# Half-size scan loads, four weight buffers, and a denser interleaving of weight preparation with the first sublayer

**Profiler page.** How to read it: one execution, slowest core, us unless ns; L and a number is a source line. 1 busy time by engine, 2 the same in 40 slices (tenths; PEclk the granted TensorE clock), 3 DMA queues, 4 the chain that set the end, 5 groups by cost and what they waited for, 6 DMA issues and landing times.

```text
span 8189.3 us, 63816 instructions; the slowest of 8 cores (8137.9 to 8189.3 us)
## 1 busy us (share of the span) xinstructions
PE 4336.2 (53%) x21256; PEld 1877.0 (23%) x21256; DVE 2088.9 (26%) x2823; ACT 1926.8 (24%) x3336; POOL 156.6 (2%) x232
## 2 busy tenths in 40 slices
PE   0365223015564658635546677455646586356566
PEld 0121111002222223312222233122222233122222
DVE  1311122124441011134430020244410111344400
ACT  1232110003331031223330054033310312233300
POOL 1000011100000000000000000000000000000000
PEclk9888666557777879767778888777778787677788
DMA  5533333230113221130122233401132211211132
GB/s 107 138 85 95 87 104 105 73 115 31 39 36 103 82 85 52 52 103 31 39 71 94 84 104 101 162 31 39 33 107 82 84 40 60 100 39 37 44 112 85
DMA packets 426565, 629.36 MB, mean 77 GB/s; under 512 B 195714, under 2 KB 296194, under 8 KB 418051
## 3 DMA queue, kind: packets, MB, share of 16 engines
q1 hardware_dynamic: 399012, 545.56, 20.7%
q0 software_dynamic: 27232, 79.71, 4.2%
HBM read 478.37 MB, written 163.58 MB: 78 GB/s over the span
## 4 chain that ended last, share of the span: by engine, by line
PE 45%; DMA 23%; ACT 11%; DVE 10%; issue 7%; SPq 3%; ACTq 0%; DVEq 0%; POOL 0%; POOLq 0%
PE psA L804 7%; PE psC L914 7%; PE psB L804 6%; PE psD L914 5%; DMA hiTb<-hiT_s 5%; DMA xring<-xscr_a 5%; DMA winb<-win_s 4%; DMA wtern<-W 4%; ACT hB L836 3%; SPq L255 3%; ACT hstage L870 2%; PE psA L606 2%; PE psT L300 2%; PE psA L958 2%; PE psB L958 1%
## 5 line engine op out<-in xcount | busy, mean ns | idle before, releaser
L914 PE MATMUL psC<-t2b,hiTb 128*128 128x512 bf16 x2048 | 571.5, 448 | 626.9 <-DMA hiTb<-hiT_s 626.9
L300 PE MATMUL psT<-identt,xib 128*128 128x128 bf16 x256 | 37.4, 300 | 1390.6 <-DVE xib L788 1390.6
L804 PE MATMUL psA<-t1b,xiT 128*128 128x512 bf16 x2048 | 590.6, 440 | 57.3 <-ACT xiT L791 57.2
L823 DVE TENSOR_REDUCE colA<-hB 128x1 f32<-128x4096 f32 x64 | 282.9, 4420 | 1031.6 <-ACT hB L811 1031.6
L804 PE MATMUL psB<-t1b,xiT 128*128 128x512 bf16 x2048 | 516.6, 398 | 0.0
L914 PE MATMUL psD<-t2b,hiTb 128*128 128x512 bf16 x2048 | 453.1, 379 | 0.0
L914 PEld LDWEIGHTS psC<-t2b,hiTb 128*128 128x128 bf16 x2048 | 224.0, 112 | 961.3 <-issue 803.6
L606 PE MATMUL psA<-xlnTa,winb 128*128 128x512 bf16 (+1 forms) x960 | 227.7, 385 | 247.7 <-SPq L597 224.1
L922 DVE SCALAR_TENSOR_TENSOR oring<-psC,ws_pp,xring 128x512 f32<-128x512 f32 x64 | 48.0, 750 | 1210.9 <-PE psC L918 1210.9
L300 PEld LDWEIGHTS psT<-identt,xib 128*128 128x128 bf16 x256 | 22.2, 126 | 1401.2 <-issue 1401.2
L300 PE MATMUL psT<-identt,ternb 128*128 128x128 bf16 x256 | 36.4, 294 | 574.5 <-DVE ternb L487 574.5
(11 more groups left out here) (185 smaller groups left out, 6345.7 us busy)
## 6 DMA issues: line engine op xcount, KB each, us to landing
xring<-xscr_a SPq DMA_DIRECT2D x192, 512.0 KB, 3.9
hiT_s<-hstage SPq DMA_DIRECT2D x512, 128.0 KB, 1.9
hiTb<-hiT_s SPq DMA_DIRECT2D x64, 1024.0 KB, 6.2
xring<-x_in SPq DMA_DIRECT2D x64, 512.0 KB, 4.4
p_wscan<-W SPq DMA_DIRECT2D x64, 512.0 KB, 4.2
wtern<-W POOLq DMA_DIRECT2D x64, 512.0 KB, 4.7
xscr_a<-oring SPq DMA_DIRECT2D x64, 512.0 KB, 2.9
t1b<-t_s SPq DMA_DIRECT2D x16, 2048.0 KB, 18.0
```

The costliest lines, as they stand in the source:

```text
L300: (lambda e, b=b, j=j, ps=ps: e.matmul(ps[:, (b - j) * 128:(b - j + 1) * 128], src_fn(b), identt[:], start=True, stop=True)),
L804: P.op("tensor", (lambda e, dcc=dcc, hc2=hc2, ps=ps: e.matmul(ps[:, 0:512], xiT[:, dcc * 128:(dcc + 1) * 128], t1b[:, dcc * H + hc2 * 512: ...
L823: h1 = P.op("vector", lambda e, pA=pA, hs=hs: e.reduce_max(pA, hs, AX, apply_absolute_value=True), deps=gel, fence=True)
L914: P.op("tensor", (lambda e, hcc=hcc, eh=eh, ps=ps, slh=slh: e.matmul(ps[:, 0:512], hiTb[:, slh * H + hcc * 128: slh * H + (hcc + 1) * 128] ...
```

**Timings so far.**

| | before |
|---|---|
| time, median of 2 runs | 8254.59 us (8193.57 to 8315.62) |
| profiled execution, its time | 8190.82 us |
| its span, slowest core (core 3) | 8189.3 us |
| spans of the 8 cores | 8137.9 to 8189.3 us |
| granted TensorE clock, mean of each core | 0.767 to 0.771 |
| PE busy | 4336.2 us (53%) |
| DVE busy | 2088.9 us (26%) |
| ACT busy | 1926.8 us (24%) |
| POOL busy | 156.6 us (2%) |

**Computes.**

```python
# x: (16, 2048, 1024) float32
x = x + attn_a(layernorm(x))   # W_in -> depthwise causal conv (3) -> q, k, v; v = k*v;
                               # depthwise causal conv (4); y = q*v; W_out
x = x + ffn(layernorm(x))      # bitlinear(1024->4096), exact gelu, bitlinear(4096->1024)
x = x + attn_b(layernorm(x))   # single-head causal attention of width 1024
x = x + ffn(layernorm(x))      # same FFN weights

def bitlinear(x, W, b):
    w_scale = clip(mean(abs(W)), EPS, None)
    Wq = clip(round(W / w_scale), -1, 1) * w_scale        # ternary weights
    x_scale = clip(max(abs(x), axis=-1), EPS, None)
    xq = clip(round(x * (127 / x_scale)), -128, 127) * (x_scale / 127)
    return einsum('bnd,hd->bnh', xq, Wq) + b
```

**Change tried.** Scan loads are [128, 512] float32, where they were [128, 1024], so there are 128 of them for W1 and W2 together, where there were 64. The hooks pop more pieces: 4 after a layernorm tile (was 2), 3 within a window (was 2), 5 before a W_out tile (was 3). The ternary pieces of W1 and W2 alternate in L2, and L3 is empty. With hooks, the W_in product has four weight buffers, where it had two. The first gate names only the identity, the causal mask and the constants.

```diff
-    prep_done = [l_bin, l_sw, l_sb, l_iw, l_ib, l_bqk, l_bo, l_bv, l_id, l_ca,
-                 o_ones_b, o_ones_f, o_half]
+    prep_done = [l_id, l_ca, o_ones_b, o_ones_f, o_half]
...
-                ld = dma("sync", wscan[:, par * 1024:(par + 1) * 1024], src, deps=gd)
+                ld = dma("sync", wscan[:, par * 512:(par + 1) * 512], src, deps=gd)
                 rs = P.op("vector", (lambda e: e.reduce_sum(scol[:, scol_c:scol_c + 1],
-                          wscan[:, par * 1024:(par + 1) * 1024], AX, apply_absolute_value=True)),
+                          wscan[:, par * 512:(par + 1) * 512], AX, apply_absolute_value=True)),
...
-        s1_sl = [mk_scan_init(st_s1, accv)] + [mk_scan(W1v[:, a:a + 1, :], a % 2, st_s1, accv, 0)
-                                               for a in range(H // 128)]
-        s2_sl = [mk_scan_init(st_s2, accv2)] + [mk_scan(W2v[:, a:a + 1, d0 * 1024:(d0 + 1) * 1024],
-                                                        (a * 4 + d0) % 2, st_s2, accv2, 1)
-                                                for a in range(D // 128) for d0 in range(4)]
+        s1_sl = [mk_scan_init(st_s1, accv)] + [mk_scan(W1v[:, a:a + 1, d0 * 512:(d0 + 1) * 512],
+                                                       (a * 2 + d0) % 2, st_s1, accv, 0)
+                                               for a in range(H // 128) for d0 in range(2)]
+        s2_sl = [mk_scan_init(st_s2, accv2)] + [mk_scan(W2v[:, a:a + 1, d0 * 512:(d0 + 1) * 512],
+                                                        (a * 8 + d0) % 2, st_s2, accv2, 1)
+                                                for a in range(D // 128) for d0 in range(8)]
...
-        L2 = ([mk_tail(st_s1, accv, ws1_pp, ws1i_pp, "ws1i", H * D)] + tern1 +
-              [mk_tail(st_s2, accv2, ws2_pp, ws2i_pp, "ws2i", H * D),
+        t12 = []
+        a1, a2 = list(tern1), list(tern2)
+        while a1 or a2:
+            if a1:
+                t12.append(a1.pop(0))
+            if a2:
+                t12.append(a2.pop(0))
+        L2 = ([mk_tail(st_s1, accv, ws1_pp, ws1i_pp, "ws1i", H * D),
+               mk_tail(st_s2, accv2, ws2_pp, ws2i_pp, "ws2i", H * D),
                mk_bw("bw1", "ws1i", b1w_row, b1_row, l_b1r),
-               mk_bw("bw2", "ws2i", b2w_row, b2_row, l_b2r)])
-        L3 = tern2
+               mk_bw("bw2", "ws2i", b2w_row, b2_row, l_b2r)] + t12)
+        L3 = []
...
             if hook:
-                hook(2)
+                hook(4)
...
         WGv = 1 if hooks else 4
+        NWB = 4 if hooks else 2
...
-             rsb("winb", [128, 2 * WGv * D], BF16) as winb, \
+             rsb("winb", [128, NWB * WGv * D], BF16) as winb, \
...
-            win_prev = [None, None]
+            win_prev = [None] * NWB
...
                     if hkw and c % 4 == 0:
-                        hkw(2)
+                        hkw(3)
...
-                    wb = (c // WG) % 2
+                    wb = (c // WG) % NWB
...
                 if hky:
-                    hky(3)
+                    hky(5)
...
-                with nc.sbuf_tensor("p2_wscan", [128, 2 * 1024], F32) as p_wscan, \
+                with nc.sbuf_tensor("p2_wscan", [128, 2 * 512], F32) as p_wscan, \
```

**After the run.** Run time went up by 1.2%.

The changed kernel takes 8311.53 us (median of 12 runs, 8258.15 to 8393.7); the kernel before takes 8207.86 us beside it (median of 11 runs, 8179.36 to 8315.62). The ratio of the two is 1.0115, 95% interval 1.0081 to 1.0148: slower by about 94 us (66 to 121 us of some 8190), inside the stated range. In some executions of either kernel the cores of one die, or of both, show a lower granted clock and take longer; the ratio compares the executions without this, so it is not the ratio of the two medians.

What follows compares the result with a forecast made beforehand. In the first sublayer of the first sequence, in-order transfers were taken to set the pace, with PE mostly idle. Terms -16 + 95 + 15 - 15 = +79 us on 8191; forecast 8285 us, range 8180 to 8390.

Steps and rivals of the forecast that it cites:

- The main cause: Layernorm phase: twice the pieces per tile bring 21 W_qkv blocks here, serial chains that hold the in-order tiles back; about 95 us more.
- The layernorm term: Layernorm phase, 144 us before: 21 W_qkv blocks at 10.8 us make 227 us, perhaps 250; about 95 us more.
- The chain inside a block: One load and one staging buffer make each W_qkv block serial load, transposes and store; stores 10.8 us apart at the tightest.
- The start: Start of the first sublayer: the shorter gate lets W_in copies start near 4 us, not 19.88 us; about 16 us less.
- The windows: W_in product windows: half-size scans block SyncE's queue more often in the first windows, and four buffers buy little; about +15 us.
- four buffers buy little: Windows: each weight load ends in a wait on SyncE's queue, so four weight buffers gain little; no separate size.
- the scans block the queue more often: Windows: half-size scans block SyncE's queue about once per hook, a little shorter, but more often in the first windows; +15 us.
- W_out and ternary work: Last stage: pieces stay 10.8 us each, interleaving saves none, about two more W_out tiles hide under POOL's chain; -15 us.
- The other side: Rival: added blocks overlap halved scans, layernorm grows only 20 us, four buffers save 60 us in windows; about 8120 us.

**Why the prediction was right, and where it was not.**

**The main cause was named and is shown.** The change makes the kernel 1.15% slower (interval 0.81% to 1.48%), about 94 us, because it pops twice as many pieces of weight preparation after each layernorm tile, which moves 11 of the W_qkv blocks from the windows, where they were largely hidden, to the layernorm phase, where nothing hides them. There 22 blocks (were 11) form one serial chain of load, transposes and store, and the tiles wait behind it in PE's and ACT's order. The phase grew from 138.4 to 254.6 us. With 11 blocks moved there in the kernel before and as many scans moved out, nothing else changed, it grew to 241.4 us. With the blocks back at 11 in the changed kernel it fell to 192.8 us although it then held more scans. With the scans left out and the 22 blocks kept it was still 227.7 us. That windows hide blocks is seen where all 24 stand in them: they took 610.5 us, less than with 2 blocks (685.7 us) or 13 (681.7 us).

**The layernorm term was 21 us too small.** It was put at +95 us, from 10.8 us for each of 21 blocks, perhaps 250 us in all; it measured +116 us. About 6 us of the difference lie in the phase before, which was taken as 144 us and measures 138.4 us up to the first window product. The rest is the count and the price of the blocks: the first hook of the windows pops a 22nd block ahead of the first product, and a block takes 11.6 us on average (254.6 / 22), where the term was sized by the tightest spacing seen, 10.8 us. The scans are in that: without them a block took 10.3 us.

**The chain inside a block is as described.** Two load buffers and two staging buffers for the blocks, with two weight buffers in the windows, brought the phase to 200.2 us, against 250.4 us with two weight buffers alone: the next load is then issued 0.9 us after a store, where it had waited 3.8 us for the store to land.

**The start was put at -16 us and measured -12.3 us.** The start near 4 us was too early: the shorter gate lets the W_in copies begin at 5.77 us instead of 19.88 us, 14.1 us earlier. Some 2 to 3 us more went to their first four loads, 28.8 us together where they took 25.9 us before.

**The windows: the step that was off is "four buffers buy little".** +15 us were forecast and +4.0 us measured. That the scans block the queue more often was right and sized somewhat small: with two weight buffers and all else of the change the windows took 703.1 us, 21 us more than before. Four buffers took 17 us of that back. Each load does end in a wait on SyncE's queue, but with two buffers that queue also waited for the product two blocks back before it could issue the next load.

**Why scans block the queue was left open, and it is the larger lever.** The scans of W1 and W2 take turns, and the k-th of each uses the same one of two buffers, so the second of a pair waits on SyncE's queue until the first is reduced. These waits in the windows, core 3 (us in total, times, longest), before, changed, and the changed kernel with 65 scans moved ahead of the windows:

```profile
SPq L122 <- DVE p_scol L408: 101.0, 16, 32.5
```

```profile
SPq L122 <- DVE p_scol L407: 211.0, 27, 32.4
```

```profile
SPq L122 <- DVE p_scol L407: 89.8, 9, 18.3
```

The waits of some 32 us stand between two windows, where the queue of the kernel before stood up to 27.6 us for products as well, so the sums are no loss as they stand. In the last of the three, pairs are mostly split over two hooks: two scans are issued in 0.82 us, where three took 4.25 us in the changed kernel. PE's waits for weight loads fell from 292.8 to 216.2 us (core 3, without the one wait ahead of the first product), and the windows took 75 us less with 18 such waits fewer, an estimate of 4.2 us for each. That run moved the blocks and 22 scans too; none changed the buffers alone.

**A halved scan costs more than half.** The transfers landed in 3.4 us where the full-size ones took 4.2 us, as the rows of issues say, before and then changed (size of each, median us to landing):

```profile
p_wscan<-W SPq DMA_DIRECT2D x64, 512.0 KB, 4.2
```

```profile
p_wscan<-W SPq DMA_DIRECT2D x128, 256.0 KB, 3.4
```

So 128 loads of 3.4 us, where the next of a pair has to wait for the landing, cost the queue more than 64 of 4.2 us. The Trainium skill, "DMA: Bandwidth & Descriptors", section "Anatomy of one DMA — SWDGE (gpsimd) path", puts a fixed cost of about 2.0 us on each transfer whatever its size, with the bytes on top. These two rows agree in kind: half the bytes saved 0.8 us. The scans are issued from SyncE, and the section is on the GpSimd path, so these rows do not test its figure.

**W_out and ternary work was sized well**: -15 us forecast, -13.6 us measured. Its 10.8 us for a piece fit the 32 pieces of the flush (345 / 32); the 32 ahead of it took 11.6 us each (371 / 32), with W_out tiles between them. Interleaving W1 and W2 saves no piece, since all 64 stand in one queue order. That the gain comes from more W_out tiles hidden under them was argued and has no run of its own.

**The other side did not occur.** The rival had the added blocks overlap the halved scans, with 20 us for the layernorm phase and 60 us gained in the windows by four buffers; measured were 116 and 17 us. That the time lies within 2% was right for the stated reason. That the sum of +79 us came so near to +97 us was partly luck: 21 us too little in the layernorm phase stood against 11 us too much in the windows.

**What to carry to other kernels.**

Here background work fed into in-order queues cost its own latency where the stage that hosted it was shorter than that work's serial chain. So count, for each stage, the chains' lengths and not their busy time, and put the long chains (here 10 to 12 us of load, transposes and store) under the stage with the most work per slot. Raising the pieces per hook moves different kinds of work together: here the scans could go early and the W_qkv blocks should have stayed late, and one list that held both in fixed turns tied them. When two streams take turns, give each its own buffers, or number the buffers over the merged order: here a pair on one buffer made SyncE's queue wait 27 times for the 85 scans of the windows. A buffer that is freed by a store's landing puts that landing into every turn of the chain.

**What was not expected of the hardware and the schedule.**

The order of pieces alone is worth more than the whole change. With 65 scans first and every W_qkv block in the windows, the four stages of the changed kernel ended at 1642.8 us, against 1823.6 us with its own order and 1726.2 us before. Of these 181 us, 111 lie ahead of the first window product and 75 in the windows (the W_out stage gave 8 back). The first part has two causes that no run separates: no block's chain stands there, and no tile waits for the first block, for which PE waited up to 126 us while it stood behind the 24 W_in copies. Against the kernel before nearly all of the gain, 71 of 83 us, lies in the windows. There is a cost on the other side: beside the tiles and scans the W_in copies ended at 170.4 us instead of 147.2 us.

The first four W_in loads took 6.5 to 8.6 us in the changed kernel (core 6), and about 4.4 us later. It isn't the first moments of the launch alone: in the kernel before the first such load was issued at 19.88 us and took 9.0 us, the fourth at 42.33 us and took 6.7 us. It isn't the scans alone either: without them the first four still took 5.2 to 6.1 us (core 6). Nor is it the bias loads alone, for which the load at 19.88 us had waited. What slows them was not isolated; the loads of the first input tiles are in flight in each of these cases.
